# Filters in 64x64 tiles of TensorE and new written engine orders in a four-layer graph network

## What was changed

Each filter product of 64 rows by 128 columns of weights is written as two products of 64 by 64, for the two halves of the 128 features; a unit has four products instead of two, on four quarters of the array. The order strings of all five engines are replaced. On TensorE filter steps stand more often alone: between the first message step and the first input step the string has 51 runs of consecutive F in place of 37 (the same 62 steps), and 70 runs of M in place of 56. On SyncE the step M that loads the adjacency blocks moves from before the fifth R to behind the sixth. GpSimd writes `less` first, and TensorE waits for it at its start. `keep_busy` is new but is never called: no K stands in the order, and both counts of FIRST_BUSY are 0. The strings of ScalarE and VectorE (not shown) have the same steps in another order.

```diff
@@ -66,6 +66,7 @@
 SETS = 4 * TILES
 OUTER_BUFS, SI_BUFS, R_BUFS = 4, 4, 3
 Z_BANK, FILL_BANK, N_BANKS, IN_BANKS = 6, 7, 1, 6
+FIRST_BUSY = (0, 0)
 B_ROWS = ("mean", "var", "r2", "m2", "svar", "sr2", "sm2", "d4", "rstd", "ir2", "im2",
           "w1", "w2", "w3", "n1", "n2", "i1", "i2", "z", "zm", "ratio",
           "q", "zr", "o", "w", "t", "p", "f", "s15", "s16", "s17", "s18", "s19", "s22", "x2", "x2_1",
@@ -81,34 +82,36 @@
 STREAMS = {f"{letter}{g}": (name, g) for letter, name in zip("abcd", CHAINS) for g in range(GROUPS)}
 ORDER = {
     "sp": (
-        "A*4 M A*2 b0 R*2 b0*3 R*2 b1 M R b1*3 c0 R*2 b2 R c1 b2*3 c2 d0 d1 d2"),
+        "A*2 M A*4 b0*4 R*4 b1 R b1*3 c0 R M R b2 R c1 b2*3 c2 d0 d1 d2"),
     "gp": (
-        "G H G H G H G H G*3 a0 b0 G b0*3 O*4 c0 O*2 Z*2 O*4 a1 O*4 b1 O*2 b1 Z b1*2 O*6 c0 O*4 c0 O a2 O b2*2 c0 "
-        "c1 b2*2 d0*2 c1 O*4 c1 d0 c1 c2 d1*2 c2*2 d1 c2 d2*3"),
+        "G H G H G H G H G*2 a0 b0 G b0 G b0 O*3 b0 O c0 O a1 O Z O*9 b1 Z*2 O b1*3 O*4 c0 O*6 c0 O*2 a2 b2*2 c0 b2 "
+        "c1*2 b2 d0*2 O*4 c1 d0 c1 c2 d1 c2 d1 c2 d1 c2 d2*3"),
     "pe": (
-        "W M*2 F*2 W M*2 F M*2 S M F*2 M*3 S M*2 F*2 M*2 S M*2 F*2 M S M*2 F*2 M*2 S M*2 F*2 M*2 F S F M*5 S M*2 "
-        "F*2 M*2 S M*2 F*2 M*2 S M*2 F*2 M*2 S M*2 F*2 M*2 S M*2 F*2 M*2 F*2 M*2 S M*2 S M*2 F*2 M*2 S M*2 F*2 M*2 "
-        "F S M*2 F*2 M*2 S M*2 a0 M*2 F*2 a0 M*2 S*2 F M a0 M*2 F M*2 a0 F M a0 M*2 a0 M*2 F*2 S F S F M*2 F M*2 S "
-        "M*2 F*2 M*2 S M*2 F*2 M*2 b0 M*2 S b0 M*2 b0 M*2 b0 F*2 S b0 M*2 F*2 M*2 S M S M*2 F*2 M*2 F*2 M*2 S F M*2 "
-        "F*2 S M*2 a1 M*2 a1 F M a1 M*2 S M a1 M*2 a1 S M a1 F*2 S M*2 I M*2 c0 I S I D*2 I D I D I D I D I D b1 I "
-        "D b1 I D b1 I D b1 I D b1 I D a2 I D I D I D a2 D a2*4 I*2 D I D c0 I D c0 I D c0 I D c0 I D I D b2 I D b2 "
-        "I D b2 I D b2 I D*2 c1*4 I c1 I d0 D I d0 D I D*2 d0*4 c2 d0 c2*4 d1*7 d2*6"),
+        "W F*2 M*2 F M*2 F M*2 F M*2 F M S M F M*2 S M*2 S M F M*2 F M S F*2 M F W M*2 S M*2 F M F M*2 F M S M*4 S "
+        "M F M S M*2 F*2 M F*2 M*2 F S M*2 F M S M F M*2 F M*2 S M F M F M S F M*2 F M*2 S M F*2 M F M*2 F*2 M*2 S "
+        "M*2 F M S F M*2 F M*2 S M*2 a0 M S a0 F*2 M a0 M*2 F M S M a0 M*2 a0 M*2 a0 M S F M F M*2 F*2 M*2 S F M*2 "
+        "S M*2 F M*2 F S M*2 F*2 M S M*2 F b0 M*2 b0 M b0 M F M b0 M S b0 M F*2 M F M*2 S M F M*2 F S M*2 S M*2 F "
+        "M*2 S F*2 M a1 M F M*2 a1 F a1 M*2 F S M*2 a1 F a1 M S M a1 M*2 S I M*2 I S I c0 D*2 I D I D I D I b1 D I "
+        "b1 D I D b1 I D I b1 D b1 I D I D*2 a2 I*2 a2 I D a2*2 D a2 D a2 I I D I D c0 I c0 D I c0 D I c0 I D*2 I D "
+        "I D I b2*2 D b2*2 D I I D D c1*2 c1*2 I c1 I d0 D d0 I*2 D*2 d0*2 D d0*2 c2 d0 c2*3 c2 d1*7 d2*2 d2 d2*3"),
...
@@ -152,6 +155,12 @@
     def before(self, engine):
         if self.last is not None:
             engine.wait_ge(*self.last)
+
+
+def times_of(engine, token):
+
+    turns = [turn.partition("*") for turn in ORDER[engine].split()]
+    return sum(int(times or 1) for name, _, times in turns if name == token)
 
 
 def each(step, items):
@@ -578,12 +587,12 @@
             pool.before(GP)
 
 
+        then(GP.memset(less[:], -LN2), (i_less, 0))
         for graph in range(2):
             then(GP.iota(off_i[halves[graph], :], [[0, 1]], base=0, channel_multiplier=1), (i_ident, graph))
         then(GP.memset(ident[:], 0.0))
         then(GP.affine_select(out=ident[:], in_=ident[:], compare_op=ALU.not_equal, fill=1.0,
                               base=0, pattern=[[-1, P]], channel_multiplier=1), (i_ident, 2))
-        then(GP.memset(less[:], -LN2), (i_less, 0))
         then(GP.memset(ones[:], 1.0))
         then(GP.memset(w2sel[:], 0.0), (i_less, 1))
         pool.before(GP)
@@ -729,6 +738,8 @@
         run("gp", main, {"lead": lead, "pair": pair, "mix": mix, "last": last})
 
     def pe_program():
+        reached, met = [0], [0]
+
         def filters(n):
 
             tile, s = n // PARTS, n % PARTS
@@ -737,9 +748,12 @@
                 PE.wait_ge(s_gauss, 2 * tile + s + 1)
             before(PE, s_ssp, n - 1)
             for graph in range(2):
-                last = PE.matmul(pre(n)[:, graph, :], W1two[halves[graph], :],
-                                 G[tile % G_BUFS][halves[graph], part * BANK:(part + 1) * BANK], start=True, stop=True)
+                for half in halves:
+                    last = PE.matmul(pre(n)[half, graph, :], W1two[halves[graph], half],
+                                     G[tile % G_BUFS][halves[graph], part * BANK:(part + 1) * BANK],
+                                     start=True, stop=True)
             last.then_inc(s_pre, 1)
+            met[0] = n + 1
 
         def messages(m):
 
@@ -794,6 +808,7 @@
                                          OUTER[s % OUTER_BUFS][rows_of(c), j, u].rearrange("p a m -> p (a m)"),
                                          start=True, stop=True)
             last.then_inc(s_pair, 1)
+            reached[0] = s + 1
 
         def dots(s):
 
@@ -812,6 +827,16 @@
                                      start=head, stop=True, skip_group_check=True)
             last.then_inc(s_dot, 1)
 
+        def keep_busy():
+
+            before(PE, s_silu, 8 * TILES if reached[0] == 4 * TILES else 2 * reached[0] - 1)
+            if met[0]:
+                PE.wait_ge(s_ssp, met[0])
+            if reached[0]:
+                PE.wait_ge(s_prod, 2 * UNITS)
+            PE.matmul(PS[:, 4 * reached[0] % IN_BANKS, :], less[:], less[:].unsqueeze(1).broadcast_to([P, 4, P]),
+                      start=True, stop=True)
+
         def turn(n, g, src):
             free(n)
             for k in range(SIZES[g]):
@@ -950,11 +975,16 @@
             yield
 
 
+        PE.wait_ge(i_less, 1)
+        for n in range(FIRST_BUSY[0]):
+            keep_busy()
         PE.wait_ge(i_ident, 3)
         PE.wait_ge(i_h, 1)
         for k in range(TILES):
             end = PE.transpose(TURNED[:, k, :], iH[:, k, :], ident[:])
         end.then_inc(i_turned, 1)
+        for n in range(FIRST_BUSY[1]):
+            keep_busy()
         arrived(PE, "w1")
         filters(0)
         arrived(PE, "wa")
@@ -986,7 +1016,7 @@
             PE.matmul(TWO[:, 0:P], W["WrT"][:], W["Wub"][:], start=True, stop=True).then_inc(i_products, 1)
 
         main = {"F": each(filters, range(2, UNITS)), "M": each(messages, range(2 * UNITS)), "S": each(sums, range(TILES * BATCHES)),
-                "W": each(lambda n: (turn_weights, multiply_weights)[n](), range(2)), "I": each(inputs, range(4 * TILES)),
+                "W": each(lambda n: (turn_weights, multiply_weights)[n](), range(2)), "K": each(lambda n: keep_busy(), range(times_of("pe", "K"))), "I": each(inputs, range(4 * TILES)),
                 "D": each(dots, range(4 * TILES))}
```

## The computation

```python
# h: 128 graphs x 64 nodes x 128; e = A = adj: 128 x 64 x 64; 64 offsets (NG), 128 features (NF)
diff = e[:, :, :, None] - offsets
g = jnp.exp(coeff * diff * diff)
h = ssp(jnp.einsum('bijg,fg->bijf', g, W1) + b1)          # filters: ssp(x) = softplus(x) - ln 2
Wf = jnp.einsum('bijf,gf->bijg', h, W2) + b2              # messages
rf = jnp.einsum('bjd,fd->bjf', r, Wa)
Am = A[:, :, :, None]
Wf = Wf * Am
y = jnp.einsum('bjf,bijf->bif', rf, Wf * Am)              # sums
y = ssp(jnp.einsum('bif,df->bid', y, Wd1) + bd1)
y = jnp.einsum('bid,ed->bie', y, Wd2) + bd2
```

## Where the time went without the edit

| | before |
|---|---|
| median of 3 timed runs | 482.44 us (481.57 to 482.87) |
| the profiled execution: its own time | 484.93 us |
| its slowest core (core 5): span | 483.1 us |
| spans of the eight cores | 470.0 to 483.1 us |
| busy over the span: PE, PEld, DVE, ACT, POOL | 79%, 55%, 57%, 64%, 18% |
| PE busy in 20 to 80 us, 80 to 140 us | 55.96, 59.50 us of 60 |
| PE busy in 400 to 484 us, DVE, ACT | 45.41, 50.62, 30.36 us of 84 |
| granted TensorE clock, 80 to 240 us / 280 to 340 us / 400 to 484 us | 1.00 / 0.81 / 0.58 |

### Profiler output for the unedited kernel

How to read it: one execution, slowest core, us unless ns; L and a number is a source line. 1 busy time by engine, 2 the same in 40 slices (tenths; PEclk the granted TensorE clock), 3 DMA queues, 4 the chain that set the end, 5 groups by cost and what they waited for, 6 DMA issues and landing times.

```text
span 483.1 us, 10581 instructions; the slowest of 8 cores (470.0 to 483.1 us)
## 1 busy us (share of the span) xinstructions
PE 380.4 (79%) x4048; PEld 266.8 (55%) x4048; DVE 273.3 (57%) x977; ACT 310.1 (64%) x403; POOL 89.1 (18%) x145
## 2 busy tenths in 40 slices
PE   0797999999999999999999879952898218745343
PEld 0565877877768786788678645421554006434231
DVE  4253433443534378867957662663738962876862
ACT  1877989894865959942734868883649834832321
POOL 4220010100000000011015434413423234012010
PEclk9998899999999999999999988985789857855555
DMA  8889453506425080005750262262650420000000
GB/s 170 129 185 214 91 113 66 110 3 130 90 65 111 3 174 3 1 3 129 96 73 2 39 97 44 78 120 66 102 69 3 88 56 5 24 3 22 1 16 5
DMA packets 38353, 33.78 MB, mean 70 GB/s; under 512 B 15136, under 2 KB 36768, under 8 KB 37152
## 3 DMA queue, kind: packets, MB, share of 16 engines
q1 hardware_dynamic: 38304, 33.11, 35.5%
HBM read 29.17 MB, written 3.67 MB: 68 GB/s over the span
## 4 chain that ended last, share of the span: by engine, by line
PE 45%; DMA 16%; ACT 11%; SPq 10%; DVE 10%; issue 8%; POOL 1%; DVEq 0%; ACTq 0%; POOLq 0%
PE PS L752 16%; DMA f_gauss<-in_adj 12%; PE PS L740 8%; PE PS L792 6%; SPq L447 4%; PE PS L773 3%; PE PS L810 3%; SPq L481 3%; PE PS L824 2%; ACT f_h L1031 2%; DVE f_small L1238 2%; SPq L484 2%; ACT L999 2%; PE PS L840 2%; ACT f_gauss L1008 2%
## 5 line engine op out<-in xcount | busy, mean ns | idle before, releaser
L1762 DVE TENSOR_TENSOR f_prod<-PS,f_rf 128x512 f32<-128x512 f32 x128 | 87.9, 690 | 93.1 <-PE PS L752 92.2
L752 PEld LDWEIGHTS PS<-w_W2T,f_h 128*128 128x128 f32 x1024 | 121.7, 194 | 28.5 <-issue 25.1
L752 PE MATMUL PS<-w_W2T,f_h 128*128 128x128 f32 x1024 | 133.4, 284 | 0.5 <-ACT f_h L1022 0.4
L1022 ACT ACTIVATE f_h<-PS,c_b 128x1024 f32<-128x1024 f32 x64 | 68.3, 1111 | 37.3 <-PE PS L740 37.1
L1031 ACT ACTIVATE f_h<-PS,c_att_b 128x1024 f32<-128x1024 f32 x64 | 67.9, 1109 | 23.2 <-PE PS L792 22.8
L740 PE MATMUL PS<-f_gauss,W1two 64*128 64x512 f32 x256 | 67.8, 638 | 5.2 <-ACT f_h L1022 3.5
L999 ACT ACT_TABLE_LOAD x46 | 59.0, 1283 | 0.8
L638 POOL TENSOR_TENSOR f_gauss<-a_by_i,a_by_j 128x256 f32<-128x256 f32 x64 | 39.2, 639 | 63.0 <-PE PS L792 35.1
L792 PE MATMUL PS<-f_gauss 32*128 32x128 f32 x768 | 33.4, 315 | 15.1 <-issue 9.4
L792 PEld LDWEIGHTS PS<-f_gauss 32*128 32x128 f32 x768 | 28.5, 215 | 29.8 <-issue 20.9
L810 PE MATMUL PS<-f_h,w2sel 128*32 128x512 f32 x256 | 38.2, 675 | 6.3 <-ACT f_h L1031 6.3
(11 more groups left out here) (243 smaller groups left out, 416.0 us busy)
## 6 DMA issues: line engine op xcount, KB each, us to landing
f_gauss<-in_adj SPq DMA_DIRECT2D x14, 1024.0 KB, 12.5
f_gauss<-hw_d SPq DMA_DIRECT2D x96, 64.0 KB
f_gauss<-in_adj SPq DMA_DIRECT2D x4, 512.0 KB, 9.5
f_prod<-hw_d SPq DMA_DIRECT2D x32, 64.0 KB
att_d<-a_att SPq DMA_DIRECT2D x3, 256.0 KB, 2.1
x<-in_x SPq DMA_DIRECT2D x2, 256.0 KB, 3.7
f_at<-in_adjT SPq DMA_DIRECT2D x2, 256.0 KB, 10.9
hw_d<-b_xc SPq DMA_DIRECT2D x2, 256.0 KB, 2.4
```

The costliest lines, as they stand in the source:

```text
L752: last = PE.matmul(post(m)[:, b_of * P:(b_of + 1) * P], H[n % H_BUFS][:, graph, b_of * P:(b_of + 1) * P], W["W2T"][:], start=True, stop=True)
L1022: A.activation(H[n % H_BUFS][:], pre(n), ACT.Softplus, bias=cols["b1"][:]).then_inc(s_ssp, 1)
L1762: V.tensor_tensor(PR[m % PR_BUFS], post(m).rearrange("p (b f) -> p b f", b=4), rf, MU).then_inc(s_prod, 1)
```

## Expected

TensorE was taken to bound the kernel up to about 265 us, a chain of short steps behind that. Sum: 482.4 + 2.8 (switches less tiles) - 2 (idle) - 2.8 (adjacency blocks) - 2 (tail) = 478.4 us, range 468 to 489.

## Measured

Slower: a run takes 1.5% more time than it did.

| | before | after |
|---|---|---|
| median of the timed runs | 482.0 us (481.0 to 482.87, 4 runs) | 489.35 us (486.35 to 492.49, 4 runs) |
| ratio after to before | | 1.0151, 95% interval 1.0105 to 1.0198 |
| the profiled execution: its own time / slowest core | 484.93 / 483.1 us | 489.56 / 487.8 us |
| busy over the span: PE, PEld, DVE, ACT, POOL | 79, 55, 57, 64, 18% | 78, 53, 57, 64, 18% |
| **mean of the eight cores, by the traces:** | | |

The change made the kernel 7.35 us slower (1.5%).

What follows compares the result with a forecast made beforehand.

Steps and rivals of the forecast that it cites:

- The tiles: Filter products in layer 0: four quarters side by side cost about 0.07 us less per lone unit, 2.8 us for some 40.
- The rival in which the quarters take turns: Filter products: the quarters run in turn instead of side by side, doubling the filters; about 4 chances in 100.
- The switches: TensorE's order: 14 more runs of filters and of messages, 0.40 us each, 5.6 us more; net +2.8 us after the cheaper unit.
- The idle time: TensorE idle 4.0 us between 20 and 80 us; a finer interleaving may return 2 us.
- the adjacency blocks: SyncE no longer issues them (1.40 + 1.28 us) ahead of the fifth tile's rows and the stores behind: -2.8 us.
- The later part: Behind the stage TensorE bounds: 2.8 us less for the adjacency blocks and 2 us less in the tail.
- the tail: End of the kernel, no engine full: a new order of VectorE and ScalarE may give 2 us, estimated without a row.
- The forecast's strongest slower case: 14 more switches cost their full 5.6 us on TensorE without slack, later waits only move to other transfers: 488 us.

## Afterwards

### Why the prediction was wrong

The forecast was 478.4 us, 4.0 us faster; the kernel took 489.35 us, 7.35 us slower, just outside the range of 468 to 489 us. **The main cause is the new order of layer 0, the stage that TensorE bounds.** With the new order up to the first attention product and the old one behind it, the kernel stayed at 1.0135 (1.0054 to 1.0216) of the time before, and the stretch from the weight products to the last sum at 248.4 us, for 242.4 before. With the old order there and the new one behind it, that stretch was 241.3 us. Of the 6.3 us by which it grew in the kernel after, 3.0 are filters and messages, nearly as forecast, and 2.7 are standing still, for which the forecast had 2 us less.

**The tiles: right in kind.** The forecast said that four quarters run side by side and give back 0.07 us for a lone unit, priced by the dots, which also spread eight records over four tiles. A lone unit went from 1.059 to 1.019 us, 0.04 for 0.07, and with the tiles alone the kernel took 0.9936 (0.9886 to 0.9985) of the time before. The rival in which the quarters take turns would have shown about 2.1 us for a unit, twice 1.06. The Trainium skill, on the page TensorEngine Tiling (Array Packing), under Tiling Modes, says that tiles work independently and may load weights and multiply in parallel; the trace agrees, with 1.019 us for eight records where four took 1.059.

**The switches: right in size.** The forecast charged 0.20 us for each of 14 split pairs of units and as much for its messages, 5.6 us, less 2.8 from the cheaper unit. With the new orders and the old filter product, filters rose from 61.2 to 64.4 us and messages from 126.8 to 129.0, 5.4 us together. With the tiles as well, filters came to 62.0, so 2.4 came back, less than forecast from each lone unit but some from the pairs as well: net 3.0 us for 2.8. The price does not hold backwards: with eleven lone units moved together into pairs, filters gave back 0.3 us for 1.8 and messages nothing, as the second unit of some pairs waited for ScalarE and three message steps in a row cost 3.09 us, like two runs of 1.98 and 1.09.

**The idle time: the step that failed.** The forecast held that a finer interleaving would return 2 us of TensorE's early standstill. Before 240 us the standstill only went from 3.1 to 2.8 us (to 1.5 with the old filter product in the new orders: with the tiles part of their gain became waiting), and behind 240 us it rose from 0.3 to 3.3. That new wait stood in the diff: the loads of the first two tiles' rows moved behind all four steps of the chain in front of them, and the first attention product waited for them. With those loads alone put back the standstill behind 240 us was 0.9 us and the stretch to the last sum 246.0 us for 248.7. In place of -2.0 this term was +2.7, an error of 4.7 us on a path without slack. The forecast had read SyncE's string only at the adjacency blocks, where it expected a gain, and not at the loads of rows ahead of them.

**The later part: right in size, partly by luck.** The forecast took 2.8 us off for the adjacency blocks and 2 for the tail, without a row for the latter. From the last sum to the end the mean core took 202.8 us for 207.5, 4.7 less. It is another sum than the forecast's: the stretch between the fourth and the fifth tile's first products became 3.9 us shorter and the tail behind the eighth tile's first product 0.8, while the stretch from the fifth to the eighth became 1.5 us longer and the one ahead of the fourth 1.6 shorter. How much of the 3.9 us is SyncE's was not isolated, and with the tiles alone the later part was already 205.0 us.

**The slowest core: not in the sum at all.** The mean core of the profiled execution is only 2.3 us slower: 6.3 us more in layer 0, 0.7 us more ahead of it, 4.7 us less behind it. Over the timed runs the mean of the cores rose from 475.9 us (14 runs, taken with the experiments) to 481.1, and the slowest core from 480.4 to 487.6, 2.0 us more than the mean. In the profiled execution that core had waited 7.33 us for the bias weights at its start and then run two units at half clock, 3.69 us for 1.88. The new order of layer 0 is not needed for such a wait: with the old first stage and the new rest one core waited 6.84 us at the same place, and in the kernel before one waited 2.77 us. What the late cores of the other runs waited for is open, since they left no trace; two variants of the new kernel show one candidate, the standstill in the last section. So a shorter later part bought nothing that could be measured: with the old first stage and the new rest the mean span was 471.2 us, but the slowest core's time came out between 474.83 and 488.68 us.

The forecast's strongest slower case, 488 us, came near in time for partly other reasons: it had the tiles give nothing back and the later waits only move, while the tiles did give back and the later waits did shrink.

### What to carry to other kernels

When the order of a full engine changes, price its switches from rows, and then look up, for each transfer that the new order moves later, which product of that engine waits for it: a load of rows that takes some 8 us to issue was asked for 41 us later (from 257.13 us for 215.82, core 1) and cost 3 us here, because its slack had been smaller than the move. Where a transfer is moved, look at the later ones too: with the rows put back early, the execution profiled of that variant stood still for 4.6 to 6.0 us at a later product in all eight cores. A term for idle time that the new order "may return" needs a named wait that it ends; without one it is zero. With eight cores the metric is the slowest one, so a gain in the mean core counts only if the spread of the cores stays as it was.

### What the runs showed of the hardware

TensorE can stand still for several microseconds with nothing that the program waits for. With eleven lone filter units of the new order moved together into pairs, core 1 stopped for 5.76 us ahead of an attention product of the third tile, whose last semaphore had come 6.05 us ahead of it, and cores 0, 2, 3 and 6 for 3.0 to 5.8 us ahead of the same one. With the first rows loaded early, all eight cores stopped there, for 4.6 to 6.0 us. The view of transfers on core 1 of the former, for 289 to 306 us and then for 306 to 310 (queue and kind: packets, MB, share of 16 engines):

```profile
q1 hardware_dynamic: 2480, 1.57, 65.9%
...
q1 hardware_dynamic: 47, 0.04, 8.1%
q8 instruction: 1, 0.02, 2.3%
```

While the row transfers filled the queues for 17 us, no packet of instructions came; one came at 306.7 us, as they ended, and the product started 2.9 us later. On core 5, which did not stop, the packet came at 297.0 us and the product at 300.3, 3.3 us later. In all thirteen of these stops the product started 2.9 to 3.2 us after an instruction packet; in the kernel after, which has no stop there, 4.1 to 6.6 us after the last one. That the product waited for its instructions is argued from these times, not shown by a run. The Trainium skill, on the page Runtime: NRT & Kernel Launch, under Instruction fetch mechanics, says that instructions are refilled in blocks of 16 KiB and that crossing a block is mostly hidden. The trace has packets of that size, but not the hiding: if the reading is right, a block cost up to 6.0 us where it met a burst of row transfers.

The kernel before has a stop inside one input product, where no semaphore stands (chain of waits, core 5):

```profile
287.01 0.94 PE PS L792 x22
287.95 1.43 issue
289.38 0.99 PE PS L792 x10
```

Four of its cores have it, of 1.4 to 4.1 us, all at the same record, 3.2 to 3.3 us behind an instruction packet (3.4 to 5.1 us in the four that did not stop). None has it with the tiles alone, which adds 256 records in layer 0. Those four took 209.6 us from the last sum to the end and the other four 205.4, so part of what the tiles gain may be this stop and not the filters.
